# Softmax row sums by TensorE, with ones in place of the values, in a graph-attention and mixture-of-experts kernel

### Which function is being tuned?

```python
x = x + gnn(layernorm(x), adj, Wq, bq, Wk, bk, Wv, bv, Wo, bo)
x = x + ffn(layernorm(x), gate_w, gate_b, w1, w2, w3)

# in gnn, for 64 graphs (b) and 8 heads (h)
scores = jnp.einsum('bhqd,bhkd->bhqk', q, k) / np.float32(np.sqrt(HD))
scores = jnp.where(adj[:, None, :, :] > 0, scores, jnp.float32(NEG))
attn = jax.nn.softmax(scores, axis=-1)
out = jnp.einsum('bhqk,bhkd->bhqd', attn, v)
out = out.transpose(0, 2, 1, 3).reshape(b, n, D_OUT)
return out @ Wo + bo
```

### Which lines change?

The exponentials no longer accumulate. A constant tile of ones and zeros takes the form of the values' padded pairs, and sixteen more matmul instructions a graph (eight matmuls) lay the sums, already transposed and spread over each head's 16 rows, in a free part of the output bank. VectorE inverts that 128x128 block, at the head of its step, and scales the values as before. The small reciprocal, the spread, its transpose and the copy out are gone.

```diff
+            g_.memset(ones_pair[:, 0:3:2, :], 1.0)
+            g_.memset(ones_pair[:, 1, :], 0.0)
...
+                def invert_sums(g):
+
+                    dve.wait_ge(s["sum_psum"], g + 1)
+                    wait(dve, s["o_done"], g)
+                    v.reciprocal(recip_T[:, :], out_bank[:, 2 * P:3 * P]).then_inc(s["recip_done"], 1)
+
...
+                if live(t - 2) and not (static(t) and t > G):
+                    invert_sums(t - 2)
...
-                    dve.wait_ge(s["rT_done"], g + 1)
-                    dve.wait_ge(s["pv_psum"], g + 1)
+                    dve.wait_ge(s["recip_done"], g + 1)
                     wait(dve, s["wo_psum"], g)
...
-                    dve.wait_ge(s["exp_done"], 2 * g + 2)
-                    wait(dve, s["recip_spread"], g)
-                    v.reciprocal(recip_sum[:, :], row_sum[:, (k + 1) % 2, :]).then_inc(s["recip_done"], 1)
...
-                                          ACT.Exp, bias=neg_max[:, k % 2, head:head + 1],
-                                          accum_out=row_sum[:, k % 2, head:head + 1])
+                                          ACT.Exp, bias=neg_max[:, k % 2, head:head + 1])
...
-                def recip_out(g):
-
-                    act.wait_ge(s["rT_psum"], g + 1)
-                    wait(act, s["o_done"], g)
-                    a.copy(recip_T[:, :], tr_bank[:, P:2 * P]).then_inc(s["rT_done"], 1)
...
-                    a.copy(recip_wide[:, :, :], recip_sum[:, :].unsqueeze(2).to_broadcast([P, HEADS, HD])
-                           ).then_inc(s["recip_spread"], 1)
...
                     last.then_inc(s["pv_psum"], 1)
+                    for r in range(2):
+                        for j in range(4):
+                            last = mm(out_bank[32 * j:32 * j + 32, 2 * P:3 * P],
+                                      ones_pair[:, r:r + 2, :].rearrange("p x d -> p (x d)"),
+                                      probsT[:, 2 * j + r, :], start=(r == 0), stop=(r == 1))
+                    last.then_inc(s["sum_psum"], 1)
...
                     weigh_values()
-                    pe.wait_ge(s["recip_spread"], t)
-                    if static(t):
-                        wait(pe, s["xnT_done"], upto(t + XT + 1))
-                    wait(pe, s["logit_done"], t - 3)
-                    tr(tr_bank[:, P:2 * P], recip_wide[:, :, :].rearrange("p h d -> p (h d)"), ident[:, :]
-                       ).then_inc(s["rT_psum"], 1)
```

More of the change, by code:

```diff
@@ L145, in graph_attention_moe @@
         probs, probsT = sb("probs", [P, 2, HEADS, P]), sb("probsT", [P, HEADS, P])
-        row_sum, recip_sum = sb("row_sum", [P, 2, HEADS]), sb("recip_sum", [P, HEADS])
-        recip_wide = sb("recip_wide", [P, HEADS, HD])
+        ones_pair = sb("ones_pair", [P, 3, HD])
         recip_T, o_T = sb("recip_T", [P, P]), sb("o_T", [P, P])
@@ L193, in graph_attention_moe @@
             "qk_psum", "v_psum", "qk_done", "v_done", "score_psum", "max_done", "exp_done",
-            "pt_psum", "pt0_done", "pt1_done", "pv_psum", "recip_done", "recip_spread", "rT_psum", "rT_done", "o_done",
+            "pt_psum", "pt0_done", "pt1_done", "pv_psum", "sum_psum", "recip_done", "o_done",
             "wo_psum", "x2_done", "x_bo_done", "stats2_done", "mv2_done", "x2n_done",
@@ L689, in scale_heads @@
                 def scale_heads(g):
-                    dve.wait_ge(s["rT_done"], g + 1)
-                    dve.wait_ge(s["pv_psum"], g + 1)
+                    dve.wait_ge(s["recip_done"], g + 1)
                     wait(dve, s["wo_psum"], g)
-                    v.tensor_tensor(o_T[:, :], out_bank[:, 0:P], recip_T[:, :], ALU.mult).then_inc(s["o_done"], 1)
+                    v.tensor_tensor(o_T[:, :], out_bank[:, 0:P], recip_T[:, :], ALU.mult
+                                    ).then_inc(s["o_done"], 1)
                 if live(t - 2) and not (static(t) and t > G):
@@ L699, in step @@
                     route_chosen(count)
-                g = t - 1
-                if live(g):
-                    dve.wait_ge(s["exp_done"], 2 * g + 2)
-                    wait(dve, s["recip_spread"], g)
-                    v.reciprocal(recip_sum[:, :], row_sum[:, (k + 1) % 2, :]).then_inc(s["recip_done"], 1)
                 g = t + SPREAD
@@ L782, in step @@
                 if static(t) and t == G:
+                    invert_sums(t - 1)
                     scale_heads(t - 1)
@@ L874, in probs_out @@
                     act.wait_ge(s["pt_psum"], 2 * g + h + 1)
-                    wait(act, s["pv_psum"], g)
+                    wait(act, s["sum_psum"], g)
                     a.copy(probsT[:, 4 * h:4 * h + 4, :],
@@ L878, in probs_out @@
                            ).then_inc(s["pt1_done" if h else "pt0_done"], 1)
-                def recip_out(g):
-                    act.wait_ge(s["rT_psum"], g + 1)
-                    wait(act, s["o_done"], g)
-                    a.copy(recip_T[:, :], tr_bank[:, P:2 * P]).then_inc(s["rT_done"], 1)
-                if live(t - 2) and not (static(t) and t > G):
-                    recip_out(t - 2)
                 routing = routed(t, k)
@@ L898, in step @@
                     probs_out(g, 0)
-                    act.wait_ge(s["recip_done"], g + 1)
-                    wait(act, s["rT_psum"], g)
-                    a.copy(recip_wide[:, :, :], recip_sum[:, :].unsqueeze(2).to_broadcast([P, HEADS, HD])
-                           ).then_inc(s["recip_spread"], 1)
                     probs_out(g, 1)
@@ L918, in step @@
                     exps(1)
-                if static(t) and t == G:
-                    recip_out(t - 1)
             run_steps(act, step)
@@ L1057, in step @@
                     pe.wait_ge(s["xn_done"], g + 1)
-                    wait(pe, s["rT_done"], t - 1)
+                    wait(pe, s["logit_done"], t - 4)
                     if static(t):
@@ L1084, in step @@
                     if static(t):
-                        wait(pe, s["rT_done"], upto(t - 1))
                         wait(pe, s["logit_done"], t - 4)
```

### What did one profiled run look like?

One profiled execution on the slowest core, in us unless ns is written; L12 is line 12 of the kernel. 1 busy time (PEld: TensorE's weight loads), 2 busy tenths in 40 slices (PEclk: granted clock), 3 DMA queues, 4 the chain that ended last, 5 costly groups with the idle time before them and its releaser, 6 DMA issues.

```text
span 661.0 us, 21098 instructions
## 1 busy us (share of the span) xinstructions
PE 575.7 (87%) x4692; PEld 491.7 (74%) x4693; DVE 489.1 (74%) x1783; ACT 449.7 (68%) x1925; POOL 424.6 (64%) x656
## 2 busy tenths in 40 slices
PE   2999899999999999999999689949999999999300
PEld 2788787887887888878888468838898898898300
DVE  3789989898998989989998566626666666666284
ACT  1799788898988988989998456525565565565200
POOL 5322888887787777877887557746666666557400
PEclk9999999999999999999999799969999999999755
DMA  6994000000000000000002112333332322222299
GB/s 161 291 333 134 27 26 22 31 27 27 25 24 26 25 26 25 25 26 25 25 26 71 45 58 66 107 101 93 96 89 80 88 81 75 78 69 70 75 356 337
DMA packets 61958, 56.00 MB, mean 85 GB/s; under 512 B 8607, under 2 KB 53415, under 8 KB 61888
## 3 DMA queue, kind: packets, MB, share of 16 engines
q1 hardware_dynamic: 53184, 38.34, 20.6%
q0 software_dynamic: 8704, 16.93, 7.7%
HBM read 33.00 MB, written 23.28 MB: 85 GB/s over the span
## 4 chain that ended last, share of the span: by engine, by line
PE 68%; issue 8%; POOL 5%; ACT 5%; DMA 4%; SPq 4%; DVE 4%; POOLq 0%; ACTq 0%; DVEq 0%
PE bank L1009 12%; PE bank L1170 9%; PE bank L1017 6%; PE bank L1157 5%; PE bank L1159 5%; PE bank L1162 5%; PE bank L1185 4%; PE bank L1030 4%; PE bank L1002 3%; POOL slots L425 3%; PE bank L1178 2%; DMA w_sb<-expert_rows 2%; PE bank L1099 2%; ACT probs L867 2%; PE bank L1120 2%
## 5 line engine op out<-in xcount | busy, mean ns | idle before, releaser
L468 POOL DMA_INDIRECT expert_rows<-probs,tile_in x144 | 139.8, 971 | 84.5 <-issue 58.8
L867 ACT ACTIVATE probs<-bank,neg_max 128x128 f32<-128x128 f32 x512 | 182.4, 376 | 16.4 <-DVE neg_max L668 15.1
L425 POOL DMA_INDIRECT slots<-rows,slot x128 | 134.9, 1054 | 38.4 <-issue 38.1
L1009 PE MATMUL bank<-k_parity,q_pairs 128*128 128x256 f32 x512 | 134.0, 384 | 0.0
L801 DVE TENSOR_TENSOR q_pairs<-q_pairs,bank 128x256 f32<-128x256 f32 x144 | 60.7, 421 | 81.8 <-ACT q_pairs L935 81.5
L935 ACT ACTIVATE q_pairs<-bank 128x256 f32<-128x256 f32 x144 | 55.3, 384 | 88.4 <-PE bank L1162 88.3
L867 ACT ACTIVATION_READ_ACCUMULATOR probs<-bank,neg_max 128x1 f32 x512 | 109.0, 213 | 0.0
L1170 PEld LDWEIGHTS bank<-w_sb,probsT 128*128 128x128 f32 x576 | 86.7, 191 | 13.6 <-issue 0.7
L1009 PEld LDWEIGHTS bank<-k_parity,q_pairs 128*128 128x128 f32 x512 | 88.1, 192 | 7.3 <-issue 0.4
L668 DVE TENSOR_REDUCE neg_max<-bank 128x4 f32<-128x512 f32 x128 | 87.5, 684 | 1.1 <-PE bank L1009 1.1
L1170 PE MATMUL bank<-w_sb,probsT 128*128 x576 | 88.0, 276 | 0.1
(11 more groups left out here) (147 smaller groups left out, 1243.9 us busy)
## 6 DMA issues: line engine op xcount, KB each, us to landing
tile_in<-slots SPq DMA_DIRECT2D x144, 65.0 KB
w_sb<-expert_rows SPq DMA_DIRECT2D x16, 512.0 KB, 6.7
w_sb<-in_L_ffn_w SPq DMA_DIRECT2D x2, 2048.0 KB, 19.2
out<-x_all SPq DMA_DIRECT2D x16, 256.0 KB, 5.9
expert_rows<-probs,tile_in POOLq DMA_INDIRECT x144, 2.3
slots<-rows,slot POOLq DMA_INDIRECT x128, 2.4
slots<-fill SPq DMA_DIRECT2D x17, 65.0 KB
adj_all<-in_adj SPq DMA_DIRECT2D x1, 768.0 KB, 8.9
```

Of the source, the lines that this page charges most:

```text
L425: g_.indirect_dma_start(out=xs, out_offset=bass.IndirectOffsetOnAxis(ap=slot[:, at, u, c:c + 1], axis=0), in_=rows[:, ring, c, :], in_offs ...
L468: g_.indirect_dma_start(out=ys, out_offset=bass.IndirectOffsetOnAxis(ap=tile_in[:, u, D + 1:D + 2].bitcast(I32), axis=0), in_=tile_out[:, ...
L867: ex = a.activation(probs[:, k % 2, head, :], score_bank[2 * (k % 2) + h][:, i * P:(i + 1) * P], ACT.Exp, bias=neg_max[:, k % 2, head:head ...
L1009: last = mm(at[:, 2 * j * P:2 * (j + 1) * P], q_pairs[:, k % 2, 2 * h + j, :], k_parity[:, k % 2, :, :].rearrange("p a n -> p (a n)"), sta ...
```

### What were the times without the change?

| | |
|---|---|
| time, median of 3 | 667.4 us (663.53 to 668.36) |
| the profiled execution | 662.77 us, span 661.0 us |
| PE / DVE / ACT / POOL busy over the span | 575.7 / 489.1 / 449.7 / 424.6 us |
| exponentials, one (L867, ACT) | 376 ns, 512 of them |
| accumulator read after each (L867, ACT) | 213 ns, 512 of them |
| spread of the inverses (L901, ACT) | 332 ns, one a graph |
| copy of their transpose (L884, ACT) | 279 ns, one a graph |

### Did it help?

Slower: a run takes 2.2% more time than it did.

The changed kernel takes 680.91 us (median of 4, 678.86 to 681.93) against 665.74 us for the kernel before (median of 4: the three runs of the earlier table and one of 664.07): a ratio of 1.0215, 95% interval 1.0182 to 1.0248. It is slower by 15.2 us. The profiled execution took 678.86 us, its span is 677.1 us against 661.0 us.

A forecast was written before the change was run, and what follows sets the result against it. The prediction took TensorE to bound the attention half. With 0.1 us for TensorE, at most 0.1 back from ScalarE and VectorE without slack, it added 0.15 us a graph over 64 graphs, 9 us: 676 us, range 659 to 698.

The forecast's parts named there:

- Which engine sets the pace: Attention half, 150 to 330 us: TensorE sets the pace, busy 178.06 of 180 us; VectorE and ScalarE about 160 each.
- The TensorE term: One transpose out, sixteen small matmuls in: mask matmul 0.8 to 0.9 us after the first, not 0.74; plus 0.1 us a graph.
- The VectorE term: Reciprocal of 128 columns instead of 8 on VectorE: estimated 0.61 us, plus 0.42 us a graph.
- later maxima: VectorE, its new reciprocal first in the step and waiting for the sums, has no slack left; its maxima come later.
- its relief: ScalarE loses two copies and eight accumulator reads, over a microsecond a graph; at most 0.1 us a graph comes back.
- The 0.15 us a graph: Lengthening added to each of 64 graphs, given as 9 us in all, for 676 us.

### Why was the prediction right in its total and wrong in its parts?

**The main cause.** TensorE was the limit of the attention half and the change gave it more to do. A plain step, one without routing, is the time from one graph's value matmuls to the next graph's; it went from 5.20 to 5.49 us. The matmuls for the sums cost 0.44 us a graph (without them the shortest steps fell from 5.49 to 5.05 us) and the transpose that they replace had cost 0.15 us (5.20 us before against the same 5.05). The difference is 0.29 us a graph on the limiting engine, 18 us over 63 steps, of which 3 us came back in the steps that are not plain: 14.9 us, against 15.2 us between the medians of 665.74 and 680.91. With the sums' matmuls left out and the wide reciprocal kept the kernel took 667.05 us, as long as the kernel before, 667.04 beside it.

**Which engine sets the pace.** The prediction said that TensorE does, by its 178.06 us busy of the 180 between 150 and 330 us, and that held: 179.19 us after, and 5.49 us a plain step whether VectorE ran the reciprocal or a copy.

**The TensorE term was mis-sized, 0.1 us a graph where 0.285 was measured.** The prediction took the starts of sixteen small matmuls as 0.37 us, by taking one matmul's duration off the batch's, and supposed that the next graph's mask matmul could follow the second batch 0.8 to 0.9 us after the first began; it took 1.02 us. The second batch began 0.47 us after the first, and the mask matmul 0.55 us after the second. The trace before already had 0.58 us from the batch's start to that of the transpose behind it. In these 0.58 us is a wait of 0.20 us on the transpose's weight load, which did not go away with the transpose: in the changed kernel the mask's weight load has it. The weight load before:

```profile
250.77 0.14 PEld L1120 LDWEIGHTS bank<-ident,recip_wide 128*128 128x128 f32 x1 [0.20 <-issue]
```

Sixteen instructions in 0.44 us are 27 ns each. In the changed kernel the four transposes of half a graph's probabilities, with the same 128 moving columns over the full array, take 0.43 us from their start to that of the next matmul (253.91 to 254.34):

```profile
253.91 0.60 PE L1007 MATMUL bank<-ident,probs 128*128 128x128 f32 x4
...
254.34 0.27 PE L1041 MATMUL bank<-ident,rows 128*128 128x128 f32 x1
```

That is 0.11 us each, four times 27 ns. So the sums keep the pace of four small matmuls abreast, one in each column group of 32, and still fill TensorE for as long as four full-width transposes. The Trainium skill, page "TensorE: Matmul & The Clock Gate", in its section "Why this matters for your kernels", says that small outputs placed at different 32-partition strips of PSUM run concurrently; the trace agrees, by the 27 ns against 0.11 us.

**The VectorE term was mis-sized and put in the wrong place.** The prediction reckoned 0.61 us for the wide reciprocal from two small ones (179 ns for 4 columns, 193 ns for 8); it takes 953 ns, 1.6 times that estimate. Between 8 and 128 columns that is (953 - 193) / 120 = 6.3 ns a column, not 3.5. The swap was to add 0.42 us a graph to VectorE; it is 0.76 by these two durations. The prediction also said that VectorE would have no slack left and that its later maxima would lengthen the step. VectorE did come near its limit, 173.31 of 180 us, and ScalarE waited longer for the maxima in that stretch (14.6 us against 6.4), but TensorE waited for VectorE's scaled values only once, for 0.2 us. With a plain copy of 286 ns in place of the reciprocal the kernel took 678.52 us, 2.4 us less; the plain step stayed at 5.49 us. Only steps with routing became shorter, 4.0 us net over 63 steps; there a weight load of TensorE had stood idle for 2.3 us in eight steps, and with the copy it did not. The Trainium skill, page "VectorE: DVE Perf Modes", section "First, the fixed hardware budget", says that the reciprocal is an iterative divide with a repeat count of 8. At the page's 0.96 GHz, eight cycles a column would be 8.3 ns, an estimate from that page; the trace bears out that a column costs several cycles, and at 6.3 ns it gives fewer than eight (the small one reads SBUF and the wide one PSUM, which is in that difference too). The measurement decides.

**ScalarE.** That its relief would bring little was right: with the accumulators put back ScalarE was busy for 146.96 us of the 180 in place of 126.93 and the kernel took 680.79 us, the same as without them. The prediction allowed up to 0.1 us a graph back; about 0.05 us came, and not from the accumulators. The traces point to the copy of the transposed inverses, for which TensorE waited in every second routing step of the kernel before and which is gone; no run tested it alone.

**The sum.** The 0.15 us a graph of the prediction is not added up from its terms: 0.1 for TensorE, up to 0.1 back from ScalarE, and no figure for what VectorE's lateness costs the step. Over 64 graphs it makes 9.6 us, not 9. The measured lengthening is 0.236 us a step. So 676 us, 5 us under the measured time, came about by a TensorE term that was too small and an allowance for VectorE that stood for what TensorE itself took; that it came so near is partly luck. The reciprocal was a smaller cost: a copy in its place took about 4 us off the 63 steps, with the sums' matmuls (5.660 to 5.597 us a step) and without them (5.410 to 5.342).

### What carries over to other kernels?

Before work is moved to another engine, add up the limiting engine's order in one plain step, from start to start of its instructions; here that one sum decided most of the matter, and 55.9 us less of ScalarE's busy time (449.7 to 393.8) weighed little against 0.29 us a graph on TensorE. Small matmuls in column groups look cheap one by one, at 27 ns, but sixteen of them are 0.44 us of the limiting engine. Count an inversion in the form in which it runs: here 8 columns took 193 ns before they were spread, and the 128 that they were spread to took 953 ns. On an engine that does not set the pace even that came to only some 4 us of the kernel's time.

### What did the runs show of the hardware that was not expected?

The reciprocal took more than three times as long as a plain elementwise operation: 953 ns for 128x128 from PSUM, against 286 ns for a copy of the same block and 281 ns for the product of two. Behind a batch of sixteen 32-column matmuls the next full-width weight load came 0.20 us after the last small weight load had ended, with no semaphore that the trace shows, in the kernel before (ahead of the transpose) and after (ahead of the mask) alike, in every step between 150 and 330 us. What causes it was not tested. An exponential that accumulates costs ScalarE a further 207 to 213 ns read, but the reads lie in part under the neighbouring exponentials: with 255 of them, 52.7 us of records, ScalarE's busy time rose by 20 us.
